# Masked attention bias added by an identity product on TensorE, with keys and values staged in two buffers

### Which function is being tuned?

```python
sim = jnp.einsum('bhid,bjd->bhij', q, k)          # k, v: a null key/value ahead of the 1024 tokens
sim = sim + jnp.concatenate([null_col, attn_bias], axis=-1)
sim = jnp.where(causal_mask, neg, sim)
sim = jnp.where(mask_p[:, None, None, :], sim, neg)
attn = jax.nn.softmax(sim, axis=-1)
out = jnp.einsum('bhij,bjd->bhid', attn, v)       # then the output projection, a layer norm, the router
```

### What was edited?

The masked bias is put into the score banks by a product with the identity that starts the accumulation, and the scores are accumulated on it. Maxima (negated) and exponentials read PSUM, and the exponentials are written to SBUF. The biases of groups 0 and 1 of a block are put in place during the block before (of the first block: ahead of the query projection), those of groups 2 and 3 between the two halves of the scores. The values have two buffers, and GpSimd stages and masks a block as soon as the scores of the block before are done. The filler products inside a block are gone. Left out below: lists of semaphore names, the choice of other PSUM banks for the router's steps, and a return value of `held_here`.

```diff
@@ -251,8 +251,6 @@
         with ExitStack() as ph:
             xrow = sb("xrow", [P, D], into=ph)
             xcol = sb("xcol", [P, KD, P], into=ph)
-            nv2 = sb("nv2", [P, 2, DH], into=ph)
-            nv2T = sb("nv2T", [P, P], into=ph)
             nv2_ready, nv2_turned, nv2_kept, unseen_done, unseen_kept, wn_parts, wn_done = [
                 sem(n) for n in ("nv2_ready", "nv2_turned", "nv2_kept", "unseen_done", "unseen_kept", "wn_parts", "wn_done")]
             stats_done, xn_row, xn_t, xn_col, xn_kept, kv_done, kv_kept = [
@@ -264,10 +262,11 @@
             OT = sb("OT", [P, FC, P], into=ph)
             qT = sb("qT", [P, FC, P], into=ph)
             kblk = sb("kblk", [P, P], into=ph)
-            vblk = sb("vblk", [P, DH], into=ph)
+            vblk = sb("vblk", [P, 2, DH], into=ph)
+            nv2, nv2T = vblk, sb("nv2T", [P, P], into=ph)
             comb = sb("comb", [P, P], into=ph)
             st = sb("st", [P, 8, H], into=ph)
-            MAX, LEN, TMAX, NEG, DIF, ALPHA, RS, RL = range(8)
+            NMAX, LEN, TNEG, NEG, DIF, ALPHA, RS, RL = range(8)
             yr = sb("yr", [P, D], into=ph)
             row = sb("row", [P, D], into=ph)
             col = sb("col", [P, KD, P], into=ph)
...
             QSTEP = 4
-            KSTEP = 20
-            NEGATED = (5, 9, 13, 16)
+            KSTEP = 13
+            NEGATED = (2, 4, 6, 8)
+            SHIFTED = 9
             FSTEP = 9
             ROOTED = 7
 
@@ -405,7 +405,9 @@
             with nc.Block() as block:
                 @block.sync
                 def _(sp):
-                    for s in (bias_in, pv_done, bias_ready, row_out, k_step, k_done, q_done, dead_kept, null_done):
+                    sp.sem_inc(pv_done, 5)
+                    sp.sem_inc(biased, 5)
+                    for s in (s_done, bias_in, bias_ready, row_out, k_step, k_done, q_done, dead_kept, null_done):
                         sp.sem_inc(s, 1)
                     keys_values_sp(sp)
 
@@ -413,11 +415,10 @@
                     sp.sem_inc(o_ready, 2)
                     for s in (ot_ready, ot_high):
                         sp.sem_inc(s, 1)
-                    sp.sem_inc(sc_ready, 5)
 
                     def keys(b, qt, kt, nq, nk):
                         sp.wait_ge(bias_in, done(nk * 16))
-                        sp.wait_ge(sc_ready, done(nk * 4))
+                        sp.wait_ge(biased, done(nk * 4))
                         sp.dma_start(bias_sb[:, ds(nk % 2, 1)].rearrange("p a h k -> p (a h) k"),
                                      bias[:, ds(qt * P, P), ds(kt * P, P)].rearrange("h q k -> q h k")).then_inc(bias_in, 16)
                     live_tiles(sp, "sp_att", None, keys)
@@ -438,17 +439,20 @@
 
                     def keys(b, qt, kt, nq, nk):
                         pool.wait_ge(pv_done, done(nk * 4))
+                        pool.wait_ge(s_done, done(nk * 4))
+                        held_here(pool, 2)
+                        pool.tensor_copy(kblk[:], kT[:, ds(b * N + kt * P, P)]).then_inc(staged, 1)
+                        pool.tensor_copy(vblk[:, ds(nk % 2, 1)], v_sb[:, ds(b * QT + kt, 1)]).then_inc(staged, 1)
                         pool.wait_ge(bias_ready, done(nk * 4))
                         pool.tensor_tensor(comb[:], window[:, ds((kt - qt + QT - 1) * P, P)],
                                            hide[:, ds(b * N + kt * P, P)], ALU.add).then_inc(comb_ready, 1)
-                        pool.tensor_copy(kblk[:], kT[:, ds(b * N + kt * P, P)]).then_inc(staged, 1)
-                        pool.tensor_copy(vblk[:], v_sb[:, ds(b * QT + kt, 1)].rearrange("p a d -> p (a d)")).then_inc(staged, 1)
                         pool.wait_ge(comb_ready, nk + 1)
                         pool.wait_ge(bias_in, done(nk * 16 + 16))
                         for g in range(4):
                             part = by_bank(bias_sb[:, ds(nk % 2, 1)].rearrange("p a h k -> p (a h) k"), g)
                             pool.tensor_tensor(part, part, repeat(comb[:], 4), ALU.add).then_inc(bias_ready, 1)
                     live_tiles(pool, "pool_att", queries, keys)
+                    held_here(pool, 3).then_inc(bias_ready, 2)
 
                 @block.tensor
                 def _(pe):
@@ -456,13 +460,13 @@
 
                         pe.wait_ge(f_step, n * FSTEP + FSTEP)
                         for k in range(KD):
-                            ins = pe.transpose(pS[:, 0, k * P:(k + 1) * P], row[:, k * P:(k + 1) * P], ident[:])
+                            ins = pe.transpose(pS[:, 2, k * P:(k + 1) * P], row[:, k * P:(k + 1) * P], ident[:])
                         ins.then_inc(row_turned, 1)
 
                     def route(n):
                         pe.wait_ge(col_ready, n + 1)
                         for k in range(KD):
-                            ins = pe.matmul(pS[:, 1, 0:E0], col[:, k], rw_sb[:, k], start=(k == 0), stop=(k == KD - 1))
+                            ins = pe.matmul(pS[:, 3, 0:E0], col[:, k], rw_sb[:, k], start=(k == 0), stop=(k == KD - 1))
                         ins.then_inc(lg_done, 1)
 
                     def turn_logits(n):
@@ -489,6 +493,12 @@
 
                         for _ in range(n):
                             pe.transpose(bank, ident[:], ident[:])
+
+                    def bias_in_place(nk, g):
+
+                        pe.wait_ge(bias_ready, done(nk * 4 + g + 1))
+                        return pe.matmul(pS[:, g].rearrange("p (i k) -> p i k", k=P), ident[:],
+                                         by_bank(bias_sb[:, ds(nk % 2, 1)].rearrange("p a h k -> p (a h) k"), g), start=True, stop=False)
 
                     projected = pe.snap(keys_values_pe(pe))
                     pe.wait_ge(unseen_kept, 1)
@@ -514,15 +524,15 @@
                         pe.wait_ge(staged, nk * 2 + 2)
 
 
-                        for h in range(H):
-                            at = (h % 2) * DH
-                            if h % 8 == 0:
-                                pe.wait_ge(q_ready, nq * 2 + h // 8 + 1)
-                            ins = pe.matmul(pS[:, 2 * (h // 8) + h % 2, (h % 8 // 2) * P:(h % 8 // 2 + 1) * P],
-                                            qT[at:at + DH, h // 2], kblk[at:at + DH, :], start=True, stop=True)
-                            if h % 8 >= 6:
-                                ins.then_inc(s_done, 1)
-                        busy(pT[:, 1, 0:P], 28)
+                        def scores(half):
+                            pe.wait_ge(q_ready, nq * 2 + half + 1)
+                            for h in range(8 * half, 8 * half + 8):
+                                at = (h % 2) * DH
+                                ins = pe.matmul(pS[:, 2 * half + h % 2, (h % 8 // 2) * P:(h % 8 // 2 + 1) * P],
+                                                qT[at:at + DH, h // 2], kblk[at:at + DH, :],
+                                                start=False, stop=(h % 8 >= 6))
+                                if h % 8 >= 6:
+                                    ins.then_inc(s_done, 1)
 
                         def turn(g):
                             pe.wait_ge(p_ready, nk * 16 + 4 * g + 4)
@@ -535,28 +545,42 @@
                         def weigh(g):
                             pe.wait_ge(pt_ready, nk * 4 + g + 1)
                             for i, h in enumerate(heads(g)):
-                                ins = pe.matmul(pO[:, h // 8, (h % 8) * DH:(h % 8 + 1) * DH], PT[:, g % 2, i], vblk[:],
-                                                start=True, stop=True)
+                                ins = pe.matmul(pO[:, h // 8, (h % 8) * DH:(h % 8 + 1) * DH], PT[:, g % 2, i],
+                                                vblk[:, ds(nk % 2, 1)].rearrange("p a d -> p (a d)"), start=True, stop=True)
                             ins.then_inc(pv_done, 1)
 
+                        scores(0)
+                        bias_in_place(nk, 2)
+                        bias_in_place(nk, 3).then_inc(biased, 4)
+                        scores(1)
                         turn(0)
-                        busy(pT[:, 1, 0:P], 6)
-                        for g in range(1, 4):
-                            turn(g)
-                            weigh(g - 1)
+                        turn(1)
+                        weigh(0)
+                        bias_in_place(nk + 1, 0)
+                        turn(2)
+                        weigh(1)
+                        bias_in_place(nk + 1, 1)
+                        turn(3)
+                        weigh(2)
                         weigh(3)
 
                     def after(b, qt, nq, nk):
-                        pe.wait_ge(sc_ready, done(nk * 4 + 4))
                         turn_row(nq)
                         busy(pS[:, 3, 0:P], 14)
                         turn_heads(nq + 1)
                         route(nq)
-                        busy(pS[:, 3, 0:P], 4)
+                        busy(pO[:, 1, 0:P], 4)
                         turn_logits(nq)
                         project(nq + 1)
 
```

(97 more changed lines are left out.)

### What did one profiled run look like?

One profiled execution on the slowest core, in us unless ns is written; L12 is line 12 of the kernel. 1 busy time (PEld: TensorE's weight loads), 2 busy tenths in 40 slices (PEclk: granted clock), 3 DMA queues, 4 the chain that ended last, 5 costly groups with the idle time before them and its releaser, 6 DMA issues. The chain is left out here.

```text
span 817.9 us, 14789 instructions
## 1 busy us (share of the span) xinstructions
PE 687.3 (84%) x4680; PEld 632.0 (77%) x4681; DVE 488.6 (60%) x991; ACT 333.6 (41%) x721; POOL 409.9 (50%) x518
## 2 busy tenths in 40 slices
PE   0789987018999996799999989988999999999970
PEld 0689876018999896668888868878999999999970
DVE  3566686893111111639887789856768756667730
ACT  1244443000333232243334432226666557677730
POOL 2413320001454454325655555545678877688882
PEclk9968999558999999899999999999999999999995
DMA  7493860400799972891010002029475663652231
GB/s 247 102 201 63 254 214 7 125 4 14 239 329 302 307 230 37 269 359 34 26 40 26 27 26 80 1 76 356 146 205 148 206 179 74 182 171 41 44 47 20
DMA packets 91745, 111.61 MB, mean 136 GB/s; under 512 B 9616, under 2 KB 80656, under 8 KB 91280
## 3 DMA queue, kind: packets, MB, share of 16 engines
q1 hardware_dynamic: 71952, 87.58, 33.8%
q0 software_dynamic: 11536, 14.30, 9.5%
q10 hardware_dynamic: 8176, 8.71, 3.8%
HBM read 93.87 MB, written 17.32 MB: 136 GB/s over the span
## 5 line engine op out<-in xcount | busy, mean ns | idle before, releaser
L121 POOL TENSOR_TENSOR held<-ones 128x1 f32<-128x1 f32 x137 | 49.7, 363 | 85.5 <-DMA acc<-myg,si 34.1
L1556 POOL TENSOR_TENSOR hidl<-sums,hidh 128x512 fp32r<-128x512 f32 x40 | 52.2, 1304 | 77.1 <-ACT hidh L1752 77.1
L1965 POOL DMA_INDIRECT out<-nyg,si x51 | 79.3, 1555 | 17.5 <-issue 17.5
L1376 POOL DMA_INDIRECT nG<-ytab,gi x54 | 77.1, 1428 | 16.0 <-issue 15.7
L2077 ACT ACTIVATE nh<-npH,c_sb 128x288 f32<-128x288 f32 x128 | 63.7, 502 | 43.6 <-PE npH L2018 43.0
L1877 DVE SCALAR_TENSOR_TENSOR xc<-pY,W,xc 128x264 f32<-128x264 f32 x160 | 67.3, 483 | 0.0
L1629 PE MATMUL pU<-xparts,gparts 128*128 128x512 f32 x240 | 64.1, 403 | 2.1 <-DVE xparts L1808 2.1
L1629 PE MATMUL pG<-xparts,gparts 128*128 128x512 f32 x240 | 62.7, 396 | 1.7 <-ACT sums L1737 1.7
L1122 PEld LDWEIGHTS mpH<-mXT,w_sb 128*128 128x128 f32 x512 | 59.6, 192 | 1.7 <-DVE mXT L1153 0.9
L1141 ACT ACTIVATE mhT<-mpH,b_sb 128x128 f32<-128x128 f32 x128 | 36.2, 371 | 60.4 <-PE mpH L1122 60.3
L1640 PE MATMUL pY<-dparts,hidh 128*128 128x264 f32 x320 | 60.4, 284 | 0.0
(11 more groups left out here) (420 smaller groups left out, 1896.1 us busy)
## 6 DMA issues: line engine op xcount, KB each, us to landing
w_sb<-in_w SPq DMA_DIRECT2D x32, 1024.0 KB, 8.2
w_sb<-in_v SPq DMA_DIRECT2D x30, 1024.0 KB, 8.9
bias_sb<-in_bias SPq DMA_DIRECT2D x4, 1024.0 KB, 12.6
gw<-in_wgate SPq DMA_DIRECT2D x17, 128.0 KB, 2.2
gw<-in_wup SPq DMA_DIRECT2D x17, 128.0 KB, 2.4
acc<-zrow ACTq DMA_DIRECT2D x1, 2056.0 KB, 24.0
sums<-acc SPq DMA_DIRECT2D x4, 514.0 KB, 6.9
x_sb<-in_x SPq DMA_DIRECT2D x1, 2048.0 KB, 10.8
```

Of the source, the lines that this page charges most:

```text
L121: pool.tensor_tensor(held[:, n:n + 1], ones[:, 0:1], ones[:, 0:1], ALU.mult)
L1376: pool.indirect_dma_start(G[:, n], None, ytab, bass.IndirectOffsetOnAxis(ap=gi3[:, n:n + 1], axis=0)).then_inc(gathered, 16)
L1556: pool.tensor_tensor(hidl[:, s % 2], hid[:, s % 2], hidh[:, s % 2], ALU.subtract).then_inc(lo_ready, 1)
L1965: pool.indirect_dma_start(result, bass.IndirectOffsetOnAxis(ap=si3[:, n:n + 1], axis=0), yg[:, n], None, bounds_check=B * N - 1, oob_is_er ...
```

### What were the times without the change?

| | before |
|---|---|
| median of 3 runs | 822.88 us |
| the profiled execution's own time | 819.59 us |
| its span | 817.9 us |
| mean granted TensorE clock | 0.932 |
| busy: TensorE, VectorE, ScalarE, GpSimd | 687.3, 488.6, 333.6, 409.9 us |

### What was predicted before the run?

TensorE's work laid end to end was taken to bound a steady block (13.2 us), the change acting on about 100 of 818 us. Gains of 7.5 us and 7 us lost at the opening cancel: 822 us, range 812 to 832.

### Did it help?

The edit cost 2.5% of the run time.

The changed kernel takes 841.25 us (median of 4 runs, 840.2 to 844.12) against 821.63 us of the kernel before in the same comparison. The ratio is 1.0251, 95% interval 1.0175 to 1.0327: some 20 us slower. The prediction was 822 us, with a range of 812 to 832.

A forecast was written before the change was run, and what follows sets the result against it.

The forecast's parts named there:

- gains of 7.5 us: Attention blocks: sum of savings in two steady blocks, the last tile's second block and the tile ends, 7.5 us.
- I count 7 us lost: Opening: TensorE waits for two masked groups before the query projection, about 6 us with the two products; 7 us lost.
- until 47.56 anyway, which hides part: Opening: ScalarE's first exponentials waited for a table until 47.56 anyway, hiding part of the roughly 6 us delay.
- two steady blocks save 1 us each: Steady attention blocks: TensorE's work end to end plus the last addition takes 13.2 instead of 14.1; 1 us saved each.
- its sentence on the other side: Opening and blocks: clock stays 0.50, about 12 us lost; GpSimd delays VectorE's steps 1.2 us several times; 835 us; over 2% slower: 0.06.
- some 2 us: Steady block: first exponential follows the first half of the scores by about 1.1 us, some 2 us earlier.
- saves about 3.5: Last tile's second block: no 1.41 us wait for staging, scores no longer 3.14 instead of 2.06; about 3.5 us saved.
- 2 us over two tiles: Tile ends: masking leaves the closing scaling, which took 2.37 beside GpSimd against 1.29 alone; 2 us saved over two tiles.

The follow-up runs named there:

- both edits: Changed kernel with the first block's bias products moved behind the query projection and GpSimd's masking held until the rescaling factors are there: 826.87 us, ratio 1.0142 to the kernel before.

### Why was the prediction wrong?

The change put the masked attention bias into PSUM by identity products on TensorE and let GpSimd mask a block ahead. The kernel became 2.5% slower: 841.25 us against 821.63, and in a second comparison 838.8 against 819.24. The forecast was no change, 822 us, from gains of 7.5 us and a loss of 7. The differences, by one trace of each kernel from the second comparison: the first scores start 8.1 us later (49.20 against 41.07), the first tile of queries takes 2.4 us more, the second and third 6.6 us together, and the unchanged stages behind the attention 2.7 us. The largest single cause is the opening: TensorE waits there for the first masked bias ahead of the query projection. Of the 8.1 us, 3.8 are the later start, 3.5 the two identity products, which ran at half clock, and 0.8 the slower projection. The second cause is that GpSimd now masks the next block beside VectorE's steps, which makes the second and third tiles longer.

- **The opening, "I count 7 us lost".** The prediction charged the opening with 7 us. The right place and nearly the right size, with the wrong credit. TensorE waits 5.65 us for the first masked group ahead of the query projection. Putting that wait alone into the kernel before moved its scores by 7.7 us and made it 1.2% slower, 827.1 us; this is the largest single part of the loss. The prediction credited ScalarE's table load ("until 47.56 anyway, which hides part"). It hid 1.1 us at most: the scores moved by 8.9 us and the first exponential by 7.8. The load stands behind ScalarE's copies of the projected queries, a root, and two DMA issues, all behind the projection, and it moved from 46.26 to 54.05. A fixed time was read where the trace shows the end of a chain that starts at the thing being delayed.
- **The steady blocks, "two steady blocks save 1 us each".** These are the two blocks that had run at full clock beside an idle GpSimd. This is the step that failed most. TensorE's work was laid end to end (13.2 us) and the block taken to be as long as that. The blocks took 19.0 and 19.2 us instead of 14.1. GpSimd's four additions for the next block start 0.04 us before VectorE's two small whole-row steps, which then take 1.26 and 1.18 us instead of 0.18 and 0.17. The copy of the first transposed group stands behind them in VectorE's order, and TensorE waits 3.34 us for it. In that gap the clock falls to half: the granted clock is 0.66 from 85.7 to 95.6 us, and an identity product on one bank takes 2.02 us, where two took 1.98. With GpSimd held until the rescaling factors were computed, the small steps were short again, the wait was 1.27 us and the block took 16.3; for the kernel as a whole a gain is not shown (834.12 us, 2.3% over before). What is left of the block's loss is in later steps that GpSimd now held and in the clock, which fell all the same. The prediction named the holding-up of VectorE's steps by 1.2 us, but only in its sentence on the other side (835 us), and its lower clock stood there for the opening and not for these blocks.
- **The gain of the identity products themselves.** The first exponential came 2.3 us earlier in the block, as forecast (some 2 us), but the block's end did not follow it. The last block, with no GpSimd work beside it and the clock at 1.00, shows it clean: 14.4 us against 14.1 of an undisturbed block before. The forecast was 13.2. TensorE still waits 1.36 us for VectorE's copy, because the second half of the maxima must wait for two identity products and the second half of the scores. What VectorE gave up (four additions of 0.68 us) TensorE took on (four products of about 1 us) in the same chain. Nothing was won there.
- **The second block of the last tile, "saves about 3.5".** It saved 2.3 us against the first trace of the kernel before (from the end of the block before it, 15.96 against 13.63), and 1.7 against the second (15.31). The wait of 1.41 us for staging has gone. The slow scores (3.14 us) are no part of the kernel: the second trace had them at 2.06.
- **The tile ends, "2 us over two tiles".** The closing scaling no longer runs beside GpSimd's masking, and the saving was forecast as 2 us. Right: from the last addition to the next scores 12.4 us became 11.3, in the second trace of the kernel before 12.3 twice, so some 1.1 us at each of two tile ends.
- **The baseline.** The prediction took the first block at half clock (0.50) as the kernel's own. A second trace of the same kernel held 1.00 through it and ended the attention 6 us earlier. Which of the two was read was chance. So part of what was to be lost at the opening had already been lost in the trace that was read, and the comparison of the first two traces (11.8 us more in the attention) understates the 17.1 us of the second pair.
- **The stages behind the attention, put at nothing.** They took 2.7 us more in the second pair of traces and 8.9 in the first, though their code is unchanged.
- **What stays open.** With the first block's products behind the projection and GpSimd's masking held back, the kernel still took 826.87 us, 1.4% over before. Against the second trace of the kernel before, its own has 1.7 us more in the opening and 4.5 us in the first tile, where a low clock followed a wait of 3.01 us; but its own was the fastest of four executions (822.59), so part of the difference of the medians (10.8 us) lies in no trace. The change also took 34 filler products out of each block. No run puts them back, so what their absence adds to the low clock in TensorE's waits is not known. Why the unchanged later stages took 686.0 and 688.7 us in the changed kernel and 679.8 to 683.3 in the six other traces was not settled. Half of the first pair's 8.9 us lies at the hand-over between two expert layers: 52.4 us at a granted clock of 0.77 (from 330.3 us) against 48.0 us at 0.89 (from 316.2 us).

Two statements of the Trainium skill bear on this. "SBUF — State Buffer", in its section Who interferes with whom, says that a VectorE instruction with two SBUF inputs, and a copy in a two-port mode, contend with GpSimd, and that the one which issues second blocks fully until the other is done. The traces agree: VectorE's two-input step and its copy in SBUF rise from 0.18 and 0.17 to 1.26 and 1.18 us while GpSimd's additions run some 1.49 us each (in which mode the copy runs no trace shows). The same stood in the kernel before, in the last tile, beside the masking of 115.72 to 120.68 us:

```profile
118.23 0.69 DVE L723 TENSOR_REDUCE st<-sc 128x4 f32<-128x512 f32 x1
...
119.43 1.26 DVE L727 TENSOR_TENSOR st<-st 128x4 f32<-128x4 f32 x1
```

The maximum, with one input in SBUF, took its usual 0.69 us; the two-input step on four columns took 1.26 instead of 0.15. "TensorE: Matmul & The Clock Gate", in its part on the clock gate, says that the array's clock has two states, 1.2 and 2.4 GHz, and that TensorE's own activity decides between them. The traces show these two levels: 0.50 from 49.0 to 61.4 us in the first trace of the kernel before, after a wait of 3.00 us, and 1.00 in the second trace, after one of 1.86 us. With one wait added at the opening the same kernel had 0.50 from 57.5 to 69 us after a wait of 1.89 us in the same place, so the length of that one wait does not decide it.

### What carries over to other kernels?

When a helper engine is moved out of a quiet stretch to work ahead, look at what its steps will lie beside. A VectorE step of 0.17 us between SBUF tiles became one of 1.2 us beside GpSimd, and all that stands behind it in VectorE's order, here TensorE's next operand, waited too. A product that is put in place ahead of a loop carries its wait into the prologue: put it behind the work that doesn't need it. Trace the kernel before twice: where a stage runs at half clock in one trace only, a forecast must not count that as the kernel's own. And before crediting an engine's late step as cover for a delay, follow back what that step itself waits for.

### What did the runs show of the hardware?

The same kernel, traced twice, had most of its first attention block once at a granted clock of 0.50 and once at 1.00, with 6 us between the two, though its code and data were the same. In the slow case the clock was 0.50 from 49.0 to 61.4 us, with TensorE recorded busy for 12.14 of these 12.40 us. TensorE had waited 3.00 us ahead of it, and 1.86 us in the fast case; but 1.89 us in the kernel with one wait added was followed by 0.50 (57.5 to 69.0 us), and 1.27 us in the changed kernel with GpSimd held back by 0.50 too (90 to 92 us). So no length of wait can be read from these traces as a limit.

Small VectorE steps with two inputs in SBUF took much longer beside GpSimd's additions: on four columns 1.26 us instead of 0.15, on 16 columns 1.26 instead of 0.18. How much longer can differ from one execution to the next. One normalization step on 256 columns, each time beside the masking, took 0.48 and 1.60 us in the two traces of the kernel before, and 1.05 in the changed kernel with both edits. The 1.60 us held back ScalarE's table load behind it by 1.1 us.

The query projection of the first tile took 3.83 us at a clock of 1.00, and 6.32 and 6.35 us in two traces with a low clock. Ahead of the first of these TensorE had been idle for 8.00 us, ahead of the second for only 1.18.
